# Self-attention on pairs of heads: scores on row halves, mixing on column halves, division on the mixed values

**Profile.** The page is one execution under the profiler, slowest core; times in us unless marked ns, Lnnn a source line. Parts: engine busy times, 40 slices in busy tenths (PEclk is TensorE's granted clock), DMA queues, the critical chain, the costliest instruction groups (busy, mean ns, idle before and its releaser), DMA issues.

```text
span 1924.5 us, 23506 instructions
## 1 busy us (share of the span) xinstructions
PE 1620.6 (84%) x8024; PEld 1029.3 (53%) x8024; DVE 1108.1 (58%) x2280; ACT 784.4 (41%) x1573; POOL 72.0 (4%) x109
## 2 busy tenths in 40 slices
PE   0887999978787899997778789998867879999786
PEld 0655555555555555555565555554655645555555
DVE  4655556466565556547556556564755556665473
ACT  3223666623122466643212356662312226666241
POOL 1100000000200000000010000000001000000000
PEclk9997999999898899999989899999888989999998
DMA  8000000010000000010000000001000000000100
GB/s 205 1 1 1 1 1 1 2 62 1 17 1 1 1 1 1 1 64 1 1 18 1 1 1 1 1 1 63 1 1 18 1 1 1 1 1 1 64 1 8
DMA packets 18951, 26.23 MB, mean 14 GB/s; under 512 B 4012, under 2 KB 15488, under 8 KB 18816
## 3 DMA queue, kind: packets, MB, share of 16 engines
q1 hardware_dynamic: 16352, 22.89, 4.0%
q10 hardware_dynamic: 2464, 1.63, 0.3%
HBM read 23.20 MB, written 1.31 MB: 13 GB/s over the span
## 4 chain that ended last, share of the span: by engine, by line
PE 76%; DVE 13%; ACT 5%; issue 4%; SPq 1%; DMA 0%; DVEq 0%; ACTq 0%
PE bank L1178 16%; PE bank L1169 8%; PE scores L1149 6%; PE scores L959 5%; PE scores L1151 4%; PE scores L1150 4%; PE bank L1090 3%; PE bank L1098 3%; PE scores L1250 3%; PE bank L1274 2%; PE bank L950 2%; PE bank L1039 2%; PE bank L1028 2%; PE scores L1013 2%; PE bank L951 2%
## 5 line engine op out<-in xcount | busy, mean ns | idle before, releaser
L840 DVE TENSOR_REDUCE nmax<-scores 128x1 f32<-128x512 f32 x320 | 218.7, 690 | 273.6 <-PE scores L1151 271.9
L1178 PE MATMUL bank<-probT,vals 128*64 128x512 f32 x640 | 332.8, 614 | 1.0 <-ACT probT L458 1.0
L518 ACT ACTIVATE prob<-scores,nmax 128x512 f32<-128x512 f32 x320 | 219.0, 686 | 137.3 <-DVE nmax L840 137.3
L458 ACT ACTIVATE probT<-bank 128x512 f32<-128x512 f32 (+1 forms) x280 | 165.8, 592 | 156.9 <-PE bank L1169 155.1
L1169 PEld LDWEIGHTS bank<-ident,prob 128*128 128x128 f32 x1280 | 152.1, 140 | 102.5 <-issue 68.2
L1169 PE MATMUL bank<-ident,prob 128*128 128x128 f32 x1280 | 196.0, 276 | 0.2
L1149 PE MATMUL scores<-k_hi,q_hi 128*128 128x512 f32 x320 | 152.3, 476 | 6.3 <-DVE k_lo L828 6.3
L458 ACT ACTIVATE vals<-bank 73x512 f32<-73x512 f32 (+5 forms) x140 | 59.0, 449 | 227.9 <-PE bank L1122 74.8
L1149 PEld LDWEIGHTS scores<-k_hi,q_hi 128*128 128x128 f32 x320 | 62.2, 194 | 132.9 <-issue 66.4
L1151 PE MATMUL scores<-k_hi,q_lo 128*128 128x512 f32 x320 | 129.6, 405 | 0.0
L1150 PE MATMUL scores<-k_lo,q_hi 128*128 128x512 f32 x320 | 129.4, 404 | 0.0
(11 more groups left out here) (260 smaller groups left out, 2753.1 us busy)
## 6 DMA issues: line engine op xcount, KB each, us to landing
vals<-L_xattn_a_wk SPq DMA_DIRECT2D x4, 1280.0 KB, 5.7
vals<-L_xattn_a_wv SPq DMA_DIRECT2D x4, 1280.0 KB, 9.3
probT<-L_xattn_ff_w SPq DMA_DIRECT2D x4, 400.0 KB, 10.4
xin<-x ACTq DMA_DIRECT2D x4, 320.0 KB
out<-prob SPq DMA_DIRECT2D x4, 320.0 KB, 3.3
wo<-L_xattn_a_wo SPq DMA_DIRECT2D x1, 800.0 KB, 6.7
w2o<-L_xattn_a_wo SPq DMA_DIRECT2D x1, 800.0 KB, 10.2
vals<-L_xattn_a_wv SPq DMA_DIRECT2D x1, 640.0 KB, 4.6
```

What stands on the lines that cost most here:

```text
L458: nc.scalar.activation(out, in_, ACT.Copy, scale=scale).then_inc(done.up(), 1)
L518: nc.scalar.activation(prob[:, h % 2, i * BANK:(i + 1) * BANK], bank[i], ACT.Exp, bias=nmax[:, h % 2, i:i + 1], accum_out=rsum[:, h % 2, i ...
L840: nc.vector.tensor_reduce(nmax[:, slot, i:i + 1], bank[i], X, ALU.max, negate=True)\
L1178: last = mm(bank[6][half, :], vals[:, c, g * D1:(g + 1) * D1], probT[:, c, :], start=(c == 0), stop=(c == RT - 1))
```

**Timings so far.**

| quantity | value |
|---|---|
| time, median of 3 (lowest to highest) | 1933.74 us (1930.25 to 1939.94) |
| span of the profiled execution | 1924.5 us (no separate time of that execution is recorded; the nearest is the median above) |
| TensorE matmuls (PE) busy | 1620.6 us, 84% |
| VectorE (DVE) busy | 1108.1 us, 58% |
| ScalarE (ACT) busy | 784.4 us, 41% |
| chain that ended last | PE 76%, DVE 13%, ACT 5%, issue 4% |
| in 640 to 900 us, all self-attention and its values | PE 241.54 of 260 us, DVE 149.01, ACT 138.35, granted TensorE clock 0.98 |
| mixing, line 1178 | 332.8 us busy in 640 instructions |
| turning the probabilities, line 1169 | 196.0 us busy in 1280 instructions |
| scores, lines 1149 to 1151 | 411.3 us busy in 960 instructions |

**Reference program.**

```python
def _attention(x, ctx, wq, wk, wv, wo, bo):
    q = (x @ wq).reshape(B, N, HEADS, DHEAD).transpose(0, 2, 1, 3)
    k = (ctx @ wk).reshape(B, M, HEADS, DHEAD).transpose(0, 2, 1, 3)
    v = (ctx @ wv).reshape(B, M, HEADS, DHEAD).transpose(0, 2, 1, 3)
    sim = jnp.einsum('bhid,bhjd->bhij', q, k) * SCALE
    attn = jax.nn.softmax(sim, axis=-1)
    out = jnp.einsum('bhij,bhjd->bhid', attn, v)
    return out.transpose(0, 2, 1, 3).reshape(B, N, INNER) @ wo + bo
...
n = _layer_norm(x, ln1_g, ln1_b)
x = x + _attention(n, n, a1_wq, a1_wk, a1_wv, a1_wo, a1_bo)      # N = M = 512, 20 heads of 64
n = _layer_norm(x, ln2_g, ln2_b)
x = x + _attention(n, context, a2_wq, a2_wk, a2_wv, a2_wo, a2_bo)  # M = 77
x = _geglu_ff(_layer_norm(x, ln3_g, ln3_b), ff_w1, ff_b1, ff_w2, ff_b2) + x
```

**Change tried.** Scores, exponentials, turns and mixing go by pairs of heads. The keys of a pair share one tile; each head's scores contract over its own 64 rows of the query and key tiles and go to a bank of their own, so a row block takes two banks and two blocks are held at once. One maximum instruction covers both banks. The mixing matmuls of a pair follow each other, to the two column halves. The probabilities are not divided: the reciprocals of the sums are spread to 128x512, turned on TensorE in bank 7, copied, and multiplied with the mixed values when bank 6 is read. To hold the second pair's probabilities, `prob_odd` shares its space with the tiles of the first layer and with `w2o`, which is now loaded in every batch.

```diff
@@ -110,7 +110,6 @@
         w0vip = sb("w0vip", [P, ET, C])
         w0o = sb("w0o", [P, 2, C])
         wo = sb("wo", [P, PAIRS, C])
-        w2o = sb("w2o", [P, PAIRS, C])
         bias_row = sb("bias_row", [P, 4, C])
         b1 = sb("b1", [P, 2 * FT])
         gain = sb("gain", [P, STAGES, 2])
...
@@ -141,27 +136,37 @@
         q_lo = sb("q_lo", [P, 2, BANK], F32R)
         k_hi = sb("k_hi", [P, 2, BANK], F32R)
         k_lo = sb("k_lo", [P, 2, BANK], F32R)
-        nmax = sb("nmax", [P, 2, RT])
-        rsum = sb("rsum", [P, 2, RT])
-        rinv = sb("rinv", [P, 2, RT])
-
-
-        vgroup = sb("vgroup", [P, NG, GH, TAIL])
+        nmax = sb("nmax", [P, 2, RT, 2])
+        rsum = sb("rsum", [P, 2, RT, 2])
+        scale_at = sb("scale_at", [P, BANK])
+        prob_odd = sb("prob_odd", [P, 2, RT * BANK])
+
+
         vip = sb("vip", [P, C])
         gram = sb("gram", [P, NT])
         ip_n2 = sb("ip_n2", [P, NIP])
         ip_rn = sb("ip_rn", [P, NIP])
-        mx0 = sb("mx0", [P, H])
-        sum0 = sb("sum0", [P, H])
-        inv0 = sb("inv0", [P, H])
-        sem_q = sb("sem_q", [P, RT * 4, HB, HB])
-        q_n2 = sb("q_n2", [P, RT * H])
-        q_norm = sb("q_norm", [P, RT * H])
-        q_rn = sb("q_rn", [P, RT * H])
-        ip_p = sb("ip_p", [P, RT * H, NIP])
-        mx4 = sb("mx4", [P, RT * H])
-        sum4 = sb("sum4", [P, RT * H])
-        inv4 = sb("inv4", [P, RT * H])
+        odd_flat = prob_odd[:, :, :].rearrange("p h k -> p (h k)")
+        taken = [0]
+
+        def early(n):
+            lo = taken[0]
+            taken[0] += n
+            assert taken[0] <= 2 * RT * BANK
+            return odd_flat[:, lo:lo + n]
+
+        xin = early(RT * C).rearrange("p (t c) -> p t c", t=RT)
+        ctxin = early(E)[0:NT, :]
+        ip_sq = early(ET * NIP).rearrange("p (k n) -> p k n", k=ET)
+        ip_rep = early(ET * H * NIP).rearrange("p (k h n) -> p k h n", k=ET, h=H)
+        vgroup = early(NG * GH * TAIL).rearrange("p (g u c) -> p g u c", g=NG, u=GH)
+        mx0, sum0, inv0 = early(H), early(H), early(H)
+        sem_q = early(RT * 4 * HB * HB).rearrange("p (u j c) -> p u j c", u=RT * 4, j=HB)
+        q_n2, q_norm, q_rn = early(RT * H), early(RT * H), early(RT * H)
+        ip_p = early(RT * H * NIP).rearrange("p (u n) -> p u n", n=NIP)
+        mx4, sum4, inv4 = early(RT * H), early(RT * H), early(RT * H)
+        w2o = odd_flat[:, 0:PAIRS * C].rearrange("p (k n) -> p k n", k=PAIRS)
+        heads_of = (prob, prob_odd)
 
 
         kpair = sb("kpair", [P, 2, 2, NT])
...
@@ -363,11 +368,12 @@
             with sp.Fori(0, B) as b:
                 all_out = sp.snap(out_ready.at(b, RT))
                 out_stored = sp.snap(b * 16 + 16)
-                values_used = sp.snap(pv_mm.at(b, H))
+                values_used = sp.snap(pv_mm.at(b, PAIRS))
 
                 sp.wait_ge(pv_mm.handle, values_used)
                 for dst, name in ((w2k, "L1_xattn_a2_wk"), (w2v, "L1_xattn_a2_wv"), (wf2, "L1_xattn_ff_w2")):
                     sp.dma_start(dst, t[name].rearrange("(k p) n -> p k n", p=P)).then_inc(w2_in, 16)
+                sp.dma_start(w2o, t["L1_xattn_a2_wo"].rearrange("(k p) n -> p k n", p=P)).then_inc(w2o_in, 16)
                 sp.wait_ge(out_ready.handle, all_out)
                 sp.dma_start(out_rows[:, bass.ds(b, 1), :, :], outb[:, :, :].unsqueeze(1)).then_inc(stored, 16)
                 sp.wait_ge(stored, out_stored)
...
@@ -508,44 +514,34 @@
                         w = min(BANK, INNER - c * BANK)
                         copy(vals[:, kt, c * BANK:c * BANK + w], bank[6 + n % 2][:, 0:w], v_mm, n + 1, v_evac)
                 copy(q_hi[:, 0, :], bank[7], q_mm, 1, q_evac, scale=SCALE1)
-                for h in range(H + 1):
-                    g = h - 1
-
-                    def exps(i):
-                        act.wait_ge(mx_ready.handle, mx_ready.at(b, RT * h + i + 1))
-                        if h >= 2 and i == 0:
-                            act.wait_ge(p_tr.handle, p_tr.at(b, RT * (h - 1)))
-                        nc.scalar.activation(prob[:, h % 2, i * BANK:(i + 1) * BANK], bank[i], ACT.Exp,
-                                             bias=nmax[:, h % 2, i:i + 1],
-                                             accum_out=rsum[:, h % 2, i:i + 1]).then_inc(exp_done.up(), 1)
+                copy(k_hi[:, 0, :], bank[7], k_mm, 1, k_evac)
+                for p in range(PAIRS + 1):
+
+                    def exps(i, hh):
+                        if hh == 0:
+                            act.wait_ge(mx_ready.handle, mx_ready.at(b, RT * p + i + 1))
+                        if p >= 2 and i == 0 and hh == 0:
+                            act.wait_ge(p_tr.handle, p_tr.at(b, 2 * RT * (p - 1)))
+                        nc.scalar.activation(heads_of[p % 2][:, hh, i * BANK:(i + 1) * BANK], bank[2 * (i % 2) + hh],
+                                             ACT.Exp, bias=nmax[:, p % 2, i, hh:hh + 1],
+                                             accum_out=rsum[:, p % 2, i, hh:hh + 1]).then_inc(exp_done.up(), 1)
 
                     def turned(c):
-                        copy(probT[:, c, :], bank[4 + c % 2], p_tr, RT * g + c + 1, pt_act)
-
-                    if h < H:
-                        exps(0)
-                    if h >= 1:
-                        turned(0)
-                    if h < H:
-                        exps(1)
-                        exps(2)
-                    if h >= 1:
-                        turned(2)
-                    if h < H:
-                        exps(3)
-                    if h >= 1:
-                        turned(3)
-                    if h < H:
-                        act.wait_ge(rinv_ready.handle, rinv_ready.at(b, h + 1))
-                        for i in (2, 3):
-                            tile = prob[:, h % 2, i * BANK:(i + 1) * BANK]
-                            nc.scalar.activation(tile, tile, ACT.Copy, scale=rinv[:, h % 2, i:i + 1])\
-                                .then_inc(pn_act.up(), 1)
-                    if h % 2 == 0 and h // 2 + 1 < PAIRS:
-                        p = h // 2 + 1
-                        copy(q_hi[:, p % 2, :], bank[7], q_mm, p + 1, q_evac, scale=SCALE1)
-                    if h >= 1 and g % 2 == 1:
-                        copy(attnT[:, g // 2, :], bank[6], pv_mm, g + 1, at_evac)
+                        copy(probT[:, 2 * (c % 2), :], bank[4], p_tr, 2 * (RT * (p - 1) + c) + 1, pt_act)
+
+                    for i in range(RT):
+                        if p < PAIRS:
+                            if i == 2 and p + 1 < PAIRS:
+                                copy(k_hi[:, (p + 1) % 2, :], bank[7], k_mm, p + 2, k_evac)
+                            exps(i, 0)
+                        if i == 0 and p + 1 < PAIRS:
+                            copy(q_hi[:, (p + 1) % 2, :], bank[7], q_mm, p + 2, q_evac, scale=SCALE1)
+                        if p >= 1:
+                            turned(i)
+                        if p < PAIRS:
+                            exps(i, 1)
+                        if i == 0 and p >= 1:
+                            copy(scale_at[:, :], bank[7], scale_tr, p, scale_ready)
 
 
                 for c in range(3):
...
@@ -816,59 +810,49 @@
                     nc.vector.scalar_tensor_tensor(q_lo[:, p % 2, :], bank[7], SCALE1, q_hi[:, p % 2, :].bitcast(F32),
                                                    ALU.mult, ALU.subtract).then_inc(q_split.up(), 1)
 
-                def key_head(p, slot):
-
-                    need(k_mm, p + 1)
-                    half = slice(slot * D1, slot * D1 + D1)
-                    nc.vector.tensor_copy(k_hi[half, slot, :], bank[7][half, :]).then_inc(dve.up(), 1)
-
-                def key_rest(slot, done):
-                    own()
-                    half = slice(slot * D1, slot * D1 + D1)
-                    nc.vector.tensor_tensor(k_lo[half, slot, :], bank[7][half, :], k_hi[half, slot, :].bitcast(F32),
-                                            ALU.subtract).then_inc(done.up(), 1)
+                def key_rest(p):
+
+                    need(k_evac, p + 1)
+                    nc.vector.tensor_tensor(k_lo[:, p % 2, :], bank[7], k_hi[:, p % 2, :].bitcast(F32),
+                                            ALU.subtract).then_inc(k_split.up(), 1)
 
                 query_rest(0)
-                key_head(0, 0)
-                key_rest(0, ka_split)
-                for h in range(H + 1):
-                    slot, p = h % 2, h // 2
-                    ahead = slot == 1 and p + 1 < PAIRS
+                key_rest(0)
+                for p in range(PAIRS + 2):
+                    g = p - 1
 
                     def row_max(i):
-                        need(s_mm, RT * h + i + 1)
-                        nc.vector.tensor_reduce(nmax[:, slot, i:i + 1], bank[i], X, ALU.max, negate=True)\
+                        need(s_mm, RT * p + i + 1)
+                        two = scores[:, 2 * (i % 2):2 * (i % 2) + 2, :]
```

(213 more changed lines are left out.)

**Forecast.** The prediction took TensorE to bound the self-attention, with waits behind the reciprocal. From 1934 us it took 124 for the pairs, added 28 for batch ends and took 3 for the first load: 1835 us, range 1775 to 1890.

**Outcome.** New time over old: 0.958, so faster.

The changed kernel takes 1852.87 us (median of 4, 1850.88 to 1855.54), the kernel before 1932.05 us in the same comparison. The ratio is 0.958, 95% interval 0.956 to 0.961: faster by 79 us. The forecast was 1835 us, range 1775 to 1890.

A forecast was written before the change was run, and what follows sets the result against it.

The forecast's parts named there:

- TensorE bounds the self-attention, 20.1 us a pair: Self-attention of the kernel before: TensorE works without a pause, 20.1 us per pair of heads, 40 pairs, 804 us.
- The mixing falls by 3.5 us a pair: Self-attention mixing: two heads' matmuls back to back on different column halves save about 3.5 us a pair.
- The row halves of the scores overlap too, 3 us a pair: Self-attention scores: if row halves overlap likewise, six matmuls take what three took, 3 us less a pair.
- TensorE alone needs about 14.5 us: Self-attention pair: TensorE's work without waits, including 0.5 us for turning the scales, comes to about 14.5 us.
- The reciprocal takes 3.35 us and stands before the query rest and the turned scales, 2.5 us of idle TensorE, 17 us a pair: VectorE's 512-column reciprocal, 3.35 us, idles TensorE about 2.5 us: 17 us a pair, 124 us saved over 40.
- The maxima stay near 4.9 us a pair: VectorE in self-attention: maxima stay near 4.9 us, and VectorE rises to about 13 us a pair.
- The ends of the batches cost 7 us each, 28 us: Ends of each batch: two score buffers instead of four and a drain by whole pairs cost about 7 us, 28 us.
- A shorter first load gives back 3 us: First load: being shorter, it gives back some 3 us.
- The sum ends with the self-attention: Whole kernel: the sum 1934 - 124 + 28 - 3 = 1835 us has no term for the cross-attention.
- The removed normalizing passes give little: Normalizing passes over the probabilities: they lay beside TensorE, so removing them gives little; no size stated.
- The way to slower, halves one after the other with every wait exposed, 1975 us: Self-attention: serial row halves and every wait behind the reciprocal exposed, 20.5 us a pair, 1975 us; slower had chance 0.07.
- the base of 1934 us: Whole kernel: the starting time of 1934 us, from which the forecast's savings and costs were counted.

**Why the prediction was right in direction and 18 us short.**

**The main cause.** The kernel is 79 us faster because two heads now use TensorE at the same time: with both heads' scores on one row half the changed kernel took 1961 us instead of 1853 (108 us more), and with the two heads' mixing matmuls kept apart in three blocks of four it took 1955 us (102 us more). Each alone would use up the gain. Part of both numbers is a lower TensorE clock; between pairs that kept the full clock the difference is 2.0 and 2.9 us a pair, 80 and 116 us in 40 pairs. Dropping the division of the probabilities is not what brings the gain: with it put back, and the pairs kept, the kernel took 1839 us. The gain is only 79 us because the reciprocal, spread to 128x512 before it is taken, makes TensorE wait: with a reciprocal of 128x8 and a copy to spread it the kernel took 1726 us, 127 us less.

Point by point:

- *TensorE bounds the self-attention, 20.1 us a pair.* Right. The table of before calls 640 to 900 us all self-attention, but its last 49 us are out-projection and cross-attention; in 206 to 366 us, inside one self-attention, TensorE was busy for 160.00 of 160 us.
- *The mixing falls by 3.5 us a pair.* Right: its busy time fell from 332.8 to 190.6 us, 3.6 us for each of 40 pairs.
- *The row halves of the scores overlap too, 3 us a pair.* This was an assumption without a row. A block of scores went from about 1.6 us for two heads to 0.9 us, four times a pair, 2.8 us. That it is overlap and not a cheaper matmul shows in the kernel with both heads' scores on one row half, where a block of six such matmuls took 1.58 us. So the assumption held, but nothing in the trace of before had backed it.
- *TensorE alone needs about 14.5 us.* With the reciprocal taken on 128x8 and spread by a copy, the wait is gone and a pair takes 14.51 us. The agreement is in part luck: the forecast's own terms, 20.1 - 3.5 - 3 + 0.5, add up to 14.1 us, and nothing in it accounts for the other 0.4.
- *The reciprocal takes 3.35 us and stands before the query rest and the turned scales, 2.5 us of idle TensorE, 17 us a pair.* Duration right (3.352 us), the place right (the wait of 1.96 us ends with the query rest). The wait is shorter than forecast, but in 5 of 24 steady pairs (the last six steps of each batch) the half clock that follows adds 1.45 us, which the forecast did not have: 16.65 or about 18.1 us, mean 16.94. That the two errors nearly cancel is luck. The 124 us of this term measured 40 x (20.09 - 16.94) = 126 us.
- *The maxima stay near 4.9 us a pair.* They took 4.9 (195.2 us in 40 pairs), but that is a fall, from 5.5 (218.7 us).
- *The ends of the batches cost 7 us each, 28 us.* Mis-sized: 126 us less the 87 that the four self-attentions gained leaves 39 us, 10 a batch. The drain of the last pair waits 3.2 us for the reciprocal with nothing else to do, and 0.9 us three times for copies. With the small reciprocal and the copy the self-attentions took 633.4 us, 53 more than 40 pairs of 14.51, where the kernel before had 33 beyond its 40 pairs: so about 20 us of the 39 belong to the two score buffers and the drain by pairs, and the rest came and went with the wide reciprocal, which the forecast had not priced at the ends.
- *A shorter first load gives back 3 us.* Between the two profiled executions it is 0.8 us. That cannot be told from noise: in the profiles of the variants tried, which share this part of the code, the first query projection starts anywhere from 169.0 to 176.8 us.
- *The sum ends with the self-attention.* This step failed. The four cross-attention stretches, whose code is the same, took 371.0 us instead of 353.4, since TensorE runs at half clock for more of them (0.72 and 0.75 of full speed in the two stretches shown, 0.89 and 1.00 before). Why the clock falls there stays open. The gaps of the drain ahead do not explain it: with both heads' scores on one row half the drain had the same gaps (TensorE busy 11.38 of its last 18 us, 11.37 in the changed kernel), and the cross-attentions took 88.0 us each, as before; that kernel also has the changed kernel's extra weight load. With the small reciprocal the drain kept the full clock, and they still took 89.6 to 91.1 us. In the kernel before, one of the four took 89.5 us at a mean granted clock of 0.92, the other three 87.9 to 88.0 at 0.96. So up to 5 us a batch moved with no cause that these runs isolate.
- *The removed normalizing passes give little.* Of the change as made, right: with the division put back on the probabilities the kernel took 1839 us, 14 us less. But with the narrow reciprocal the division on the mixed values is 113 us better than that arrangement, part of it owed to a late copy of bank 6 there.
- *The way to slower, halves one after the other with every wait exposed, 1975 us.* It did not happen. With one half for both heads the kernel took 1961 us, but not in that way: the wait shrank to 1.33 us, a pair at full clock took 18.64 us instead of the 20.5 forecast, and the lower clock in 20 of 24 steady pairs (20.1 to 20.3 us) made up the rest.

Against 1835, the ends took 11 us more and the cross-attention 18 us; the first load gave 2 us less. From that come off 2 us more in the pairs, 2 us in the remaining stages, 2 us by which the base of 1934 us was high, and about 7 us by which the two profiled executions differ less than the medians (72 against 79 us), so that the miss is 18 us.

**What to carry to other kernels.**

Matmuls that use half of the array's rows or columns paid here only when they ran at the same time as one on the other half, so give two heads to the two halves, keep the two next to each other in the program (on column halves, eight turns between them took the gain away), and look at the step between starts, not at the length of one record. Take a reciprocal before spreading it: 3.35 us for 128x512 against 0.20 us for 128x8 and 0.43 us for the spreading copy. When a wait opens on TensorE, price the work behind it at the lower clock as well; and since untouched stages moved by up to 5 us a batch, leave room for that in the range.

**What the runs showed of the hardware.**

- Six matmuls of 512 columns over 64 rows, three on each row half, take 0.90 us, where three over 128 rows took 0.8 us. All on one half they take 1.58 us. The Trainium skill (TensorE: Matmul & The Clock Gate, Part 3: Packing small matmuls, row/col tiling) says that matmuls on different row groups start about 4 ns apart; the trace agrees, with 3 to 4 ns.
- The order of issue within the six did not matter (1856.7 against 1852.9 us): with one head's three ahead of the other's three in the kernel's source, the second head's first started 10 ns after the first head's first and 326 ns before the first head's second. The Trainium skill (TensorE: Matmul & The Clock Gate, Part 3: Packing small matmuls, row/col tiling) says that matmuls start and end strictly in program order; this trace does not agree across the two row halves.
- The column halves did not reach past other work: with eight turns between the two heads' mixing matmuls, their time came back almost in full (324.2 us busy; 190.6 with the two heads' matmuls next to each other, 332.8 in the kernel before).
- The same wait of 1.96 us on TensorE was followed by a granted clock of 0.60 over the next 4.1 us in one pair and by full clock in another. With a wait of 1.33 us and longer score blocks, 20 of 24 steady pairs lost the clock. The four mixing instructions took 1.98 us and 1.08 us, as the two levels of 1.2 and 2.4 GHz would have it.
- VectorE's reciprocal took 178 ns for 4 columns, 202 ns for 8, 528 ns for 60 and 3352 ns for 512, 6.25 ns a column throughout; a copy of 128x512 with the same broadcast input took 427 ns.
